# Attention and mixture-of-experts layer on eight cores: the output bias as a ninth product, a longer scatter ring, the second weight chunk between the gathers

### Which function is being tuned?

```python
q = exterior(x_bigram @ W1_q, x_bigram @ W2_q)    # 6 numbers for each of 16 heads
k = exterior(x @ W1_k, x @ W2_k)
attn = softmax(causal(q . J6 k * 6 ** -0.5))      # T = 4096, H = 16
x = layernorm(x + (attn @ (x @ W_v + b_v)) @ W_o + b_o)
scores = softmax(x @ w_router)                    # 8 experts, the best 2, renormed
y = sum over the 2 experts of w_e * ((silu(x @ gate_e) * (x @ up_e)) @ down_e)   # hidden 1408
out = layernorm(x + y)
```

### Which lines change?

The output bias is no longer added to the rows by GpSimd but by a ninth product into the projection's accumulator, of ones and three bf16 rows that together hold the bias. The key and query pieces are moved to the steps in which an accumulator has just been copied out, and VectorE does the second half of their work (`exterior_rest`) one step later. The plan moves to the end of the first block; the cleared gather buffers too, by GpSimd. The loads of the second weight chunk are issued one after every four gathers, not all ahead of them. There are 15 scatter buffers, not 8; the small parts of the down weights are loaded by one transfer for eight experts. In the last norm, ScalarE takes 512 columns, VectorE 512, and the statistics of the next four tiles come ahead of the output of these.

```diff
@@ side_table
+        starts = [step_no(g, p, 0) + LAG for p in range(8) if lo <= step_no(g, p, 0) + LAG < hi]
+            if x[0] == "kq" and starts:
+                b = min(starts, key=lambda s: abs(s - pos[i]))
...
@@ after_table, phase_ab
+            at_step["ex"][n + 1].append(i)
-            at_step["rn"][min(n + 3, SIDE_STEP["turn", i, 0])].append(i)
+            at_step["rn"][min(n + 4, SIDE_STEP["turn", i, 0])].append(i)
...
-            def add_bias(t):
-                b = xq_no(t)
-                g.wait_ge(xq_in[b], xq_count(t))
-                g.wait_ge(biased, 1)
-                g.tensor_tensor(xq[b][:], xq[b][:], bob[:], ALU.add)
-                g.drain().then_inc(xqb, 1)
...
                 for p in range(8):
                     ins = te.matmul(pB[b][:], attnT[g % 2][:, p, (t % 4) * 128:(t % 4) * 128 + 128],
-                                    wo_sb[:, p, h * 512:h * 512 + 512], start=(p == 0), stop=(p == 7))
-                return ins
+                                    wo_sb[:, p, h * 512:h * 512 + 512], start=(p == 0), stop=False)
+                te.wait_ge(biased, 1)
+                return te.matmul(pB[b][:], cst[0:96, 128:256], brow[:, 512 * h:512 * h + 512], start=False, stop=True)
...
+            g.wait_ge(av, 2 * NSTEP)
+            for b in plan.xg:
+                g.memset(b[:], 0.0)
...
+            te.wait_ge(ranked, NSLOT)
+            te.matmul(pS[0][:, 0, 0:8], cst[:, 128:256], maccb[:], start=True, stop=True).then_inc(count, 1)
...
-                if kind == "xh":
+                if kind == "wo" and k and t > LATE:
+                    norm_rows(t - 1)
+                    split_late(t - 1)
+                if kind == "xh" and t == NSLOT - 1:
                     norm_rows(t)
                     split_late(t)
                 take_side(x)
+            v.wait_ge(count, 1)
+            v.tensor_copy(plan.n_t[:], pS[0][:, 0, 0:8])
...
@@ phase_d
-    NY = 8
+    NY = 15
...
             def load_down(q, e):
-                if q % 2 == 0:
-                    g.dma_start(out=WB[1][:, e, :], in_=wd_h[q][:, e, 0:2048]).then_inc(wd_in[0], 16)
+                g.dma_start(out=WB[1 - q % 2][:, e, :], in_=wd_h[q][:, e, 0:2048]).then_inc(wd_in[q % 2], 16)
+                if e == 0 and q % 2 == 0:
                     if q:
-                        g.dma_start(out=WE[:, e, :], in_=wd_h[q][:, e, 2048:2816]).then_inc(wd_in[0], 16)
-                else:
-                    g.dma_start(out=WB[0][:, e, :], in_=wd_h[q][:, e, 0:2048]).then_inc(wd_in[1], 16)
-                    g.dma_start(out=WF[:, e, :], in_=wd_h[q][:, e, 2048:2304]).then_inc(wd_in[1], 16)
-                    g.dma_start(out=XT[:, e, 7, :], in_=wd_h[q][:, e, 2304:2816]).then_inc(wd_in[1], 16)
+                        g.dma_start(out=WE[:], in_=wd_h[q][:, :, 2048:2816]).then_inc(wd_in[0], 16)
+                elif e == 0:
+                    g.dma_start(out=WF[:], in_=wd_h[q][:, :, 2048:2304]).then_inc(wd_in[1], 16)
+                    g.dma_start(out=XT[:, 0:NE, 7, :], in_=wd_h[q][:, :, 2304:2816]).then_inc(wd_in[1], 16)
...
-            load_gu(1)
-            g.wait_ge(planned, 1)
-            g.wait_ge(zeroed, 1)
             for i in range(NI):
...
+                if i % 4 == 3 and i // 4 < NE:
+                    g.dma_start(out=WB[1][:, i // 4, :], in_=wgu_h[1][:, i // 4, :]).then_inc(w_in[1], 16)
```

More of the change, by code:

```diff
@@ L55, in quad_items, with __init__ @@
     return min(4, NI - 4 * j)
+class Plan:
+    def __init__(self, at):
+        o = A_HR
+        self.n_t = at("n_t", [128, NE], F32, o)
+        self.cmpk = at("cmpk", [128, NE, 16], F32, o + 64)
+        self.blk_t = at("blk_t", [128, NE], F32, o + 640)
+        self.cumt = at("cumt", [128, NE, NE], F32, o + 704)
+        self.cum = at("cum", [128, NE], F32, o + 960)
+        self.le = at("le", [128, NI, NE], F32, o + 1024)
+        self.lc = at("lc", [128, NI, NE], F32, o + 2304)
+        self.ei = at("ei", [128, NI], F32, o + 3584)
+        self.ce = at("ce", [128, NI], F32, o + 3744)
+        self.rk = at("rk", [128, NI], F32, o + 3904)
+        self.ni = at("ni", [128, NI], F32, o + 4064)
+        self.inv = at("inv", [128, NI], F32, o + 4224)
+        self.xrow = at("xrow", [128, NI], F32, o + 4384)
+        self.idx = at("idx", [128, NI], U32, o + 4544)
+        self.e7 = at("e7", [128, NI], F32, o + 4704)
+        self.adr = at("adr", [128, NI, 12], F32, o + 4864)
+        self.metas = at("metas", [128, NI, 4], F32, o + 6752)
+        self.hi = at("hi", [128, NI], F32, o + 7392)
+        self.t39 = at("t39", [128, NI], F32, o + 7552)
+        self.xg = [at("xg%d" % i, [128, XROW], BF16, A_W1 + 49152 + 2080 * i) for i in range(4)]
+        self.tab = at("tab", [128, NI, 12], I32, A_TAB)
 def build_program():
@@ L93, in build_program @@
         w0_in = (at("W0", [128, NE, 2048], BF16, A_W0), sem("w0"))
+        plan = Plan(at)
         with ExitStack() as st:
             phase_ab(nc, st, sem, at, xt_h, xq_h, kvalid_h, ident_h, tri_h, qsign_h, wkq_h, wv_h, bv_h, wo_h, bob_h, wr_h,
-                     ctab_h, xdisp_h, xfd_h, wgu_h, ident, ctab, cst, maccb, epsb, w0_in)
+                     ctab_h, xdisp_h, xfd_h, wgu_h, ident, ctab, cst, maccb, epsb, w0_in, plan)
         with ExitStack() as st:
             phase_d(nc, st, sem, at, wgu_h, wd_h, out_h, xdisp_h, xfd_h, hsp_h, ybuf_h,
-                    ident, ctab, cst, maccb, epsb, w0_in)
+                    ident, ctab, cst, maccb, epsb, w0_in, plan)
     return nc
@@ L126 @@
 LATE = 12
+QUIET = 8
 W0_STEP = step_base(NG - 1) + 8
@@ L158, in side_table @@
             lo, hi = lo + 6, hi - 24
+        pos = [lo + (hi - lo) * i // len(seq) for i in range(len(seq))]
+        starts = [step_no(g, p, 0) + LAG for p in range(8) if lo <= step_no(g, p, 0) + LAG < hi]
+        fixed = {}
         for i, x in enumerate(seq):
-            at_step[lo + (hi - lo) * i // len(seq)].append(x)
+            if x[0] == "kq" and starts:
+                b = min(starts, key=lambda s: abs(s - pos[i]))
+                if b not in fixed.values() and all(b > fixed[m] for m in fixed):
+                    fixed[i] = b
+        for b in starts:
+            if b not in fixed.values():
+                i = min((i for i in range(len(seq)) if i not in fixed), key=lambda m: abs(pos[m] - b))
+                if all((b > fixed[m]) == (i > m) for m in fixed):
+                    fixed[i] = b
+        for i, b in fixed.items():
+            pos = [min(s, b) if m < i else max(s, b) if m > i else b for m, s in enumerate(pos)]
+        for s, x in zip(pos, seq):
+            at_step[s].append(x)
     final = []
@@ L190, in after_table @@
                "hl": [[] for _ in range(NSTEP)], "xb": [[] for _ in range(NSTEP)],
-               "re": [[] for _ in range(NSTEP)], "rp": [[] for _ in range(NSTEP)], "xq": [[] for _ in range(NSTEP)],
+               "re": [[] for _ in range(NSTEP)], "rp": [[] for _ in range(NSTEP)], "xq": [[] for _ in range(NSTEP)], "ex": [[] for _ in range(NSTEP)],
                "send": [[] for _ in range(NSTEP)]}
@@ L194, in after_table @@
         if kind == "kq":
-            at_step["rn"][min(n + 3, SIDE_STEP["turn", i, 0])].append(i)
-            at_step["lk"][min(n + 3, SIDE_STEP["turn", i, 0])].append(i)
+            at_step["ex"][n + 1].append(i)
+            at_step["rn"][min(n + 4, SIDE_STEP["turn", i, 0])].append(i)
+            at_step["lk"][min(n + 4, SIDE_STEP["turn", i, 0])].append(i)
         if kind == "wo" and k == 0:
@@ L218, with quiet_steps @@
 AFTER = after_table()
+def quiet_steps(first, count, gap):
+    steps = []
+    n = first
+    while len(steps) < count:
+        if n >= NSTEP - 8 or not any(AFTER[k][m] for k in ("xb", "hl") for m in range(n, min(n + QUIET, NSTEP))):
+            steps.append(min(n, NSTEP - 1))
+            n += gap
+        else:
+            n += 1
+    return steps
+W0_AT = quiet_steps(W0_STEP, NE, 4)
 PAIR_END = {last_step(i) + LAG + 1: i for i in range(31)}
 def phase_ab(nc, st, sem, at, xt_h, xq_h, kvalid_h, ident_h, tri_h, qsign_h, wkq_h, wv_h, bv_h, wo_h, bob_h, wr_h,
-             ctab_h, xdisp_h, xfd_h, wgu_h, ident, ctab, cst, maccb, epsb, w0_in):
+             ctab_h, xdisp_h, xfd_h, wgu_h, ident, ctab, cst, maccb, epsb, w0_in, plan):
     sb = lambda *a: st.enter_context(nc.sbuf_tensor(*a))
@@ L255, in phase_ab @@
     bob = sb("bob", [128, D], F32)
+    brow = at("brow", [96, D], BF16, A_TAB)
     L = [sb("L%d" % i, [128, 3, C6, H], F32) for i in range(2)]
@@ L299, in phase_ab @@
     ready = sem("ready")
+    count = sem("count")
     ones = sem("ones")
@@ L314, in phase_ab @@
     recip = sem("recip")
-    xqb = sem("xqb")
     var = sem("var")
@@ L404, in _ @@
                     nxt += 1
-                if n >= W0_STEP and (n - W0_STEP) % 4 == 0 and (n - W0_STEP) // 4 < NE:
-                    e = (n - W0_STEP) // 4
+                for t in AFTER["hl"][n]:
+                    split_rows(t)
+                for t in AFTER["send"][n]:
```

(137 more changed lines are left out.)

### What does the profiler show before the change?

One profiled execution on the slowest core, in us unless ns is written; L12 is line 12 of the kernel. 1 busy time (PEld: TensorE's weight loads), 2 busy tenths in 40 slices (PEclk: granted clock), 3 DMA queues, 4 the chain that ended last, 5 costly groups with the idle time before them and its releaser, 6 DMA issues. The chain is left out here.

```text
span 1863.6 us, 33009 instructions; the slowest of 8 cores (1838.0 to 1863.6 us)
## 1 busy us (share of the span) xinstructions
PE 1493.5 (80%) x10402; PEld 844.6 (45%) x10402; DVE 692.2 (37%) x1928; ACT 802.4 (43%) x1096; POOL 407.0 (22%) x461
## 2 busy tenths in 40 slices
PE   3877887878888889898986057999999998788770
PEld 2333233322233212222222046899999996566550
DVE  3466566644444433333126523332333221000164
ACT  0144665676667678888970022111111112222223
POOL 1000011210110111111200333111002105777650
PEclk8889698988999978999986557999999999999995
DMA  8411011210110142001000453589997989785567
GB/s 147 68 23 23 2 36 39 58 30 18 29 30 12 40 69 52 30 18 63 13 1 29 91 135 102 99 147 150 158 157 120 157 135 236 144 150 109 129 187 248
DMA packets 88531, 162.29 MB, mean 87 GB/s; under 512 B 13177, under 2 KB 57993, under 8 KB 87984
## 3 DMA queue, kind: packets, MB, share of 16 engines
q0 software_dynamic: 38032, 108.08, 32.8%
q1 hardware_dynamic: 50336, 52.11, 9.2%
HBM read 206.35 MB, written 40.21 MB: 132 GB/s over the span
## 5 line engine op out<-in xcount | busy, mean ns | idle before, releaser
L645 ACT ACTIVATE PT<-pS 128x1024 bf16<-128x1024 f32 (+3 forms) x640 | 540.2, 904 | 230.9 <-PE pS L571 193.7
L1120 PE MATMUL pGU<-W,XT 128*128 x4524 | 552.0, 277 | 51.6 <-issue 47.7
L1120 PEld LDWEIGHTS pGU<-W,XT 128*128 128x128 bf16 x4524 | 435.0, 99 | 142.4 <-issue 88.9
L590 PE MATMUL pAV<-PT,Vs 128*128 128x512 bf16 (+3 forms) x1280 | 382.5, 379 | 81.6 <-DVEq L723 48.7
L571 PE MATMUL pS<-QZ,KT 64*128 64x512 bf16 (+3 forms) x1280 | 246.6, 379 | 31.1 <-ACT PT L645 28.6
L1200 ACT ACTIVATE sG<-pGU 128x512 bf16<-128x512 f32 x110 | 64.5, 587 | 340.8 <-PE pGU L1120 340.8
L571 PEld LDWEIGHTS pS<-QZ,KT 64*128 64x128 bf16 x1280 | 68.0, 94 | 290.5 <-issue 286.8
L590 PEld LDWEIGHTS pAV<-PT,Vs 128*128 128x128 bf16 x1280 | 85.5, 100 | 230.1 <-issue 209.7
L1235 DVE TENSOR_TENSOR hN<-sG,pGU 128x512 bf16<-128x512 bf16 x110 | 74.1, 673 | 277.6 <-ACT sG L1200 277.4
L1063 POOL DMA_INDIRECT ybuf<-ys,dest x156 | 155.1, 994 | 80.8 <-ACT ys L1215 44.0
L1215 ACT ACTIVATE ys<-pGU,wslot 128x256 bf16<-128x256 f32 x156 | 70.1, 474 | 198.8 <-PE pGU L1120 156.6
(11 more groups left out here) (182 smaller groups left out, 1261.5 us busy)
## 6 DMA issues: line engine op xcount, KB each, us to landing
W<-w_gu POOLq DMA_DIRECT2D x88, 512.0 KB, 16.4
W<-w_dn POOLq DMA_DIRECT2D x32, 512.0 KB
xtt<-xt POOLq DMA_DIRECT2D x16, 512.0 KB, 5.2
xqt<-xq SPq DMA_DIRECT2D x16, 512.0 KB, 4.3
out_q<-og SPq DMA_DIRECT2D x16, 512.0 KB, 3.3
hsp<-hT SPq DMA_DIRECT2D x63, 128.0 KB, 9.8
XT<-hsp SPq DMA_DIRECT2D x9, 896.0 KB, 30.1
xfd<-xsc SPq DMA_DIRECT2D x16, 256.0 KB, 2.1
```

What stands on the lines that cost most here:

```text
L590: te.matmul(pAV[i][:, q:512], Vf[:, c:c + 128], PT[n % NPT][:, i, q:512], start=(kc == 0), stop=(kc == 8 * g + 7)).then_inc(av, 1)
L645: s.activation(PT[n % NPT][:, :, q:512], pS[n % 2][:, :, q:512], AF.Exp, bias=0.0, scale=SCALE).then_inc(expd, 1)
L1120: return te.add_instruction(mybir.InstMatmult(name=nc.get_next_instruction_name(), start_tensor_calc=first, stop_tensor_calc=final, tile_s ...
```

### How long did it take before?

| | before |
|---|---|
| time, median of 3 runs | 1866.28 us (1863.73 to 1952.07) |
| the profiled execution: its time, its span | 1865.17 us, 1863.6 us (core 3, the slowest) |
| TensorE busy | 1493.5 us, 80% of the span |
| VectorE, ScalarE, GpSimd busy | 692.2, 802.4, 407.0 us |
| window 800 to 970 us (attention): TensorE, ScalarE busy, granted clock | 155.23, 150.15 us, 0.92 |
| window 1030 to 1060 us (between the blocks): TensorE busy, clock | 3.36 us, 0.50 |
| window 1060 to 1100 us: TensorE busy, share of the DMA engines | 11.38 us, 0.83 |
| window 1200 to 1500 us (gate and up): TensorE busy, share of the DMA engines | 300.00 us, 0.90 |
| window 1700 to 1780 us (down): TensorE, GpSimd busy | 64.25, 56.50 us |

### Did it help?

Faster: a run takes 3.1% less time than it did.

The changed kernel takes 1808.57 us (median of 4 runs; before, beside it, 1868.07 us), a ratio of 0.9685 (0.9658 to 0.9713): 3.2% faster, 59 us, where 36 us had been forecast. Ratios here leave out runs in which the cores of one die were disturbed. The profiled execution took 1808.97 us (span 1807.4 us, core 5).

| from, to | before | after | |
|---|---|---|---|
| start, first exponential | 51.5 us | 48.3 us | -3.2 |
| first, last exponential of attention | 918.0 | 877.3 | -40.7 |
| last exponential, first gather issued | 95.0 | 83.1 | -11.9 |
| first gather, first silu | 31.9 | 22.3 | -9.6 |
| first silu, last silu (gate and up) | 445.0 | 443.8 | -1.2 |

The account below looks back on a forecast made before the run. Bounds: TensorE in attention (ScalarE close) and gate and up, latencies between the blocks, TensorE and GpSimd in turn in down, VectorE in the last norm. Savings 11 + 17 + 8 = 36 us gave 1830 us, range 1802 to 1856.

Parts of the forecast that it names:

- Attention, forecast 11 us: Attention, bound by TensorE: 24 us back from its waits for VectorE's accumulator copies, less 13 us for added products; net 11 us saved.
- The cut in two halves: Attention: key and query work right behind the accumulator copies and cut in two returns half of TensorE's 48.7 us wait, 24 us.
- The ninth product: Attention: it adds 32 matmuls of 420 ns, 13 us, to TensorE, the busiest engine.
- off the path: Attention: GpSimd's bias adds were held to be off the path, so no gain was counted for removing them.
- Between the blocks, forecast 17 us: Passage between the blocks: first gather starts about 10 us sooner, lands perhaps 14 us sooner, half given back; 17 us saved.
- The half given back: Between the blocks: weight loads now stand between later gathers that row turns wait for, costing half of the 14 us.
- Down, forecast 8 us: Down stage: 35 of 64 small issues go, 20 us of GpSimd; TensorE bounds it nearly as much, so 8 us saved.
- The last norm, forecast nothing: Last norm: stays bound by VectorE, so no time gained.
- The way to slower: Spread loads cost 32 us against 24 gained, products 13 us, VectorE waits stay, scatters blocked 20 us: about 1907 us; chance 0.04 slower by over 2%.

### Why was the prediction right in direction and range, and too small?

The main cause of the 59 us: the pieces of other work in attention, the key and query pieces first, were moved to steps behind the copies of an accumulator, away from those in which VectorE owes masks and copies. With only the old steps put back the kernel took 0.993 of the time before, not 0.969, and attention 922.4 us instead of 877.3 us (918.0 us before). That the twelve key and query pieces carry it, and not the 18 other pieces that moved with them, is argued from the waits behind their long runs on VectorE and not shown alone. Second comes the passage between the blocks, 21.5 us.

That the time stayed inside the range of 1802 to 1856 us is in part luck. Attention gave 30 us more than its term; had the down stage given its 8 us, where it lost 4.9, and the last norm lost nothing, where it lost 4.4, the time would have been about 1791 us by these stages, an estimate.

- **Attention, forecast 11 us, measured 41 us.** The mechanism was right, TensorE's wait for VectorE's copies; the gain was mis-sized. It was taken as half of the 48.7 us of that one wait, 24 us; the wait fell to 17.4 us. All idle time of TensorE in attention fell by 18.7 us on core 3, as its waits for ScalarE grew from 28.6 to 41.5 us. What the step left out is the clock: behind many waits of 1.1 to 4.7 us the granted clock fell to 0.5, and with fewer and shorter ones core 3 spent 108 us of attention there, not 185 us. The Trainium skill, TensorE: Matmul & The Clock Gate, Part 1, says that idleness takes the array's clock to 1.2 GHz; the records agree, with 0.5 behind these waits. Of 42.4 us on that core, 23.7 us are products that ran faster. A list of waits shows only the idle part. Nor does every wait cost the clock: between 410 and 624 us of the changed kernel nine waits of 1.0 to 1.5 us left it at full speed.
- **The cut in two halves, forecast to help, does nothing.** With the work moved but unbroken, attention took 878.1 us.
- **The ninth product, 13 us forecast as a cost.** Its busy time is 12.6 us, as forecast. Whether it was a net loss hangs on the order: at the new steps, with the bias back on GpSimd and no ninth product, attention took 7.0 us more; at the old steps the same made it 7.6 us less. Why is open. That GpSimd's adds were "off the path" left something out: nobody waits for them, but VectorE's masks ran longer beside them, one 3.93 us instead of 0.29.
- **Between the blocks, forecast 17 us, measured 21.5 us.** The forecast was 10 us for the earlier plan and 14 us for loads out of the way, half of that given back later. The first two were about right: the first gather was issued 11.9 us sooner after the last exponential, and its rows were turned (transposed by TensorE) 12.0 us sooner after that. The half given back was the term mis-sized, 7 us forecast: the first silu lost 2.2 us of it, the first chunk of gate and up weights nothing (81.4 us with the loads between its gathers, 81.1 us with the loads ahead). The two gains are not independent, as the sum had them: with the loads ahead of the gathers and the plan early, the first silu came 129.3 us after the last exponential, no sooner than before (126.8 us).
- **Down, forecast 8 us, measured none** (255.5 us before, 260.4 after, within the spread of the cores). TensorE had hardly anything to win there: in the whole stage on core 3 before it waited 3.9 us for another engine, beside 45.0 us of idle time that the trace puts down to no other engine (43.6 us after), so the 20 us of GpSimd were hardly on its path. The longer ring and the wide loads were not put back one by one; two effects that cancel are not excluded. TensorE's waits in a quarter of the stage (1689 to 1753 us before):

```profile
PE pGU L1120 <- issue: 10.8, 38, 0.9
PE pGU L1120 <- ACT ys L1215: 1.7, 1, 1.7
```

- **The last norm, forecast nothing, lost 4.4 us.** That it stays bound by VectorE was right, but the change gave VectorE more to do: 256 columns of each tile more. The forecast put this at nothing. The small operation that stands once in each of its four blocks, before and after:

```profile
L1347 DVE SCALAR_TENSOR_TENSOR lnv<-mv,rst x4: 161/162/164, 1835.1 to 1853.9; 128x4 f32<-128x4 f32 x4
```
```profile
L1403 DVE SCALAR_TENSOR_TENSOR lnv<-mv,rst x4: 161/161/164, 1749.7 to 1772.6; 128x4 f32<-128x4 f32 x4
```

  From first to last are three blocks, 18.8 us before and 22.9 us after: 1.4 us a block.
- **The way to slower** had each spread load hold up its four gathers by 4 us. With the loads spread the first chunk of gate and up was no longer (82.6 us before, 81.4 after).

### What carries over to other kernels?

Where a busy engine is fed by one that works in order, look at what that one is doing when the longest waits end: moving long pieces, and what moved with them, to steps in which nothing is owed was worth 45 us of attention here, halving their length nothing. Price a wait of TensorE with the clock that it costs, not by its length alone. Before an early start is credited, ask what else its result queues behind: with the plan ready sooner and the weight loads still ahead of the gathers, nothing was gained.

### What did the runs show that was not expected?

- The granted clock fell to 0.5 behind some waits well below 2 us, and not behind others as long: in the kernel before TensorE waited 1.51 us until 397.71 us, and the clock record has the half level from 398.0 to 404.8 us.
- A transfer of eight pieces a partition costs GpSimd 0.93 us to issue, one piece 0.60 us.
- Eight weight loads between the gathers of the first chunk made it no longer (81.4 against 81.1 us).
- At the old steps the ninth product made attention longer, at the new ones shorter (7.6 and 7.0 us, one profiled execution each); the cause is open.
